# Attention block with a channel gate: shifts turned by fp32r matmuls, ScalarE's queue for residual loads and stores, a new layout of the side work

## The chip, the cores and the metric

The kernel runs on one core of one Trainium2 chip. The metric is device time in microseconds (us) of one execution, all of the batch included. TensorE is called PE, VectorE DVE, ScalarE ACT, GpSimd POOL and SyncE SP, as the profile calls them.

## The reference

Two layers on x of shape 16 x 512 x 32 x 32 (16 images, 512 channels, 1,024 tokens each), all in float32:

```python
xt = x.reshape(B, C, N).transpose(0, 2, 1)
qkv = (xt @ W_qkv + b_qkv).reshape(B, N, 8, 3 * 64)
q, k, v = jnp.split(qkv, 3, axis=-1)
attn = softmax(jnp.einsum('bihd,bjhd->bhij', q, k) * 64 ** -0.5)
res = jnp.einsum('bhij,bjhd->bihd', attn, v).reshape(B, N, 512)
x = (res @ W_out + b_out + xt).transpose(0, 2, 1)

y = relu6(einsum('rc,bc->br', w_guide, mean(x over tokens)))
y = einsum('cr,br->bc', w_fuse, y)
y = relu6((y - bn_mean) * rsqrt(bn_var + 1e-5) * bn_gamma + bn_beta)
out = x + y[:, :, None, None]
```

## The kernel before, in words

**Operands.** Every float32 operand is split into a high part rounded to fp32r and a low part (their difference), so that a product is two or three fp32r matmuls (hi x hi, hi x lo, lo x hi). A matmul has 512 columns, half of an image's tokens. ACT writes the high parts by activations, DVE or POOL the low parts by subtractions.

**Slots.** One image has 8 heads of 16 units each; a unit is a slot, called (head, unit) here, so (3, 8) is unit 8 of head 3. Units 0 to 7 are the first half of the queries, 8 to 15 the second; within a half a unit is one block of 128 keys. In each slot PE issues the two score matmuls of this unit (`scores`, lines 1192 and 1193: q.k and, against `q_shift`, the low parts and the subtracted maximum), the two value matmuls of the unit three slots earlier (`values`, lines 1206 and 1211, `LAG` = 3), and then side work. ACT takes two exponentials of each score block, one rounded (`p_hi`, line 767) and one exact (`p_raw`, line 781). POOL subtracts them into `p_lo` (line 607), DVE adds the exact ones up for the denominator (line 989). Two banks of PSUM hold scores, so the scores of a slot wait until ACT is done with those two slots earlier; three buffers hold `p_raw` and `p_lo`.

**Side work.** Three more banks (`ps_p`) are shared in turn, and each user waits for the engine that empties the bank it gets: the row maxima of the next head (`row_max`, line 1162, 16 per head, read by DVE in line 934), the projection of q and k of later heads (`qk`, line 1130, 12 matmuls in six parts per half head), the denominators (`den`, lines 1218 and 1219), the output projection (`out_proj`, line 1113, three matmuls, added by DVE to `acc` in line 952), and `shift`: the maxima of 4 blocks, a column of 128 x 4 in `top`, turned to rows of 4 x 128 by `nc.tensor.transpose` with the identity (line 1169). ACT negates these into `q_shift` (line 720), and a small DMA brings them to the row where the scores read them (`shift_operand`, line 475, 2 KB).

**DMAs between engines.** SP carries them out in the order in which they are written, each behind its own wait: the copies of k and of the low parts after each `qk` (`spread_high` and `spread_low`, lines 448, 456 and 459), the copy of q (`copy_q`, line 469), `shift_operand`, and for each half head the denominator's row to 128 partitions (line 483), its reciprocal back to DRAM (line 489) and from there to 64 partitions (line 493). With the latter POOL scales the result (`normalise`, line 622). SP also has the two large transfers of an image: the residual, x itself, into the four parts of `acc` (`load_acc`, line 408, 512 KB each) and the stores of the four parts (`store`, line 506) after ACT has added the gate (`add_gate`, line 700, 128 x 1,024). ACT's queue loads x for the next image (`load_x`).

**Where the order is set.** By tables of numbers at the head of the file: at which slots each kind of work is issued on all engines (`QK_AT`, `MAX_AT`, `DEN`, `RCP`, `JOIN`, `X_AT`, ...; a number over 15 is in the next head), and `SEAM`, a list for the stretch between two images, in which v of the next image is projected (`v`, line 1149) between the last values of one image and the first maxima of the next. The last output projection, the gate and the stores of an image (`tail`) run beside heads 0 to 2 of the next. For each item of a slot the engines' loops call their part:

```python
for of, half in due(RCP, h, u):
    spread_rcp(b, of, half)
...
if prev and (h, u) in STORE_AT:
    store(b - 1, STORE_AT[h, u])
if (h, u) in ACC_AT:
    ...
    load_acc(b, m)
```

Of the kernel before, what the change touches and what calls it, by code (L numbers as in the profile page):

```python
# [6 lines left out]
P = 128  # L7
# [26 lines left out]
QK_EARLY_AT = {11: (0,), 12: (1,), 13: (2,), 14: (3,), 15: (4, 5)}  # L34
QK_AT = {i: (1, i) for i in range(QK_PARTS)}
# [6 lines left out]
MAX_AT = {4 + i: i for i in range(12)}  # L42
MAX_LATE_AT = {i: 12 + i for i in range(4)}
SHIFT1_AT, SHIFT0_AT = 5, 13
COPY1_AT, COPY0_AT = 1, 9
# [24 lines left out]
GATE_W_AT, GATE_KEPT_AT = (0, 3), (0, 15)  # L70
# [18 lines left out]
def beside(h, u):  # L89

    items = []
    if u in MAX_LATE_AT:
        items.append(("max", h, MAX_LATE_AT[u]))
    if u in MAX_AT and h + 1 < HEADS:
        items.append(("max", h + 1, MAX_AT[u]))
    if u == SHIFT1_AT:
        items.append(("shift", h, 1))
    if u == SHIFT0_AT and h + 1 < HEADS:
        items.append(("shift", h + 1, 0))
    if u in QK_AT and h + 1 < HEADS:  # L100
        items.append(("qk", h + 1, *QK_AT[u]))
# [27 lines left out]
def side_order():  # L129


    for g in [*range(FIRST, STEPS), None, *range(FIRST)]:
        if g is None:
            yield None
            for item in SEAM:
                if item[0] in ("max", "shift"):
                    yield (item[0], 0, *(item[1:] or (0,)))
                if item[0] == "den":
                    yield ("den", HEADS - 1, 1)
                if item == ("qk", 1):  # L140
# [6 lines left out]
        if h + 1 == HEADS and u in QK_EARLY_AT:  # L147
            yield from (("qk", 0, 0, part) for part in QK_EARLY_AT[u])
# [48 lines left out]
def attention_block_kernel(nc, x, w_qkv, b_qkv, w_out, b_out, w_guide, w_fuse, gamma, beta, mean, var, out):  # L197
# [4 lines left out]
    with ExitStack() as ctx:  # L202
# [35 lines left out]
        top = sb("top", [P, 2, KT])  # L238
        ident = sb("ident", [P, P])
# [28 lines left out]
        consts_done = sem("consts_done")  # L268
        tr_ps = sem("tr_ps")
# [97 lines left out]
        guide_raw, fuse_raw = res[:, 0, :], res[:, 1, :]  # L367
        guide_t = gate_w[:, 0, :].rearrange("p (k r) -> p k r", k=CK)
# [36 lines left out]
        def _(sp):  # L405
            def load_acc(b, m):

                sp.dma_start(acc[:, m, :], x_v[b][:, m, :]).then_inc(acc_loaded[m], 16)

# [94 lines left out]
            def store(b, m):  # L504
                sp.wait_ge(y_done, b * CK + m + 1)
                sp.dma_start(out_v[b][:, m, :], acc[:, m, :]).then_inc(stored[m], 16)

            def attention(b, first, end, prev):
                for g in range(first, end):
# [19 lines left out]
                    if prev and (h, u) in STORE_AT:  # L529
                        store(b - 1, STORE_AT[h, u])  # L530
                    if (h, u) in ACC_AT:
                        m = ACC_AT[h, u]
                        if prev:
                            sp.wait_ge(stored[m], b * 16)
                        elif m == 0:

                            sp.wait_ge(w_lo_done, CK + 1)
                            sp.wait_ge(b_ps, 1)
                        load_acc(b, m)
# [33 lines left out]
            for m in range(CK):  # L573
                store(BATCH - 1, m)
            for m in range(CK):
                sp.wait_ge(stored[m], BATCH * 16)
# [3 lines left out]
        def _(pool):  # L580

            nc.gpsimd.memset(ident[:, :], 0.0).then_inc(consts_done, 1)
# [4 lines left out]
            nc.gpsimd.affine_select(out=ident[:, :], in_=ident[:, :], compare_op=ALU.not_equal, fill=1.0,  # L587
# [79 lines left out]
        def _(act):  # L667
# [34 lines left out]

            def qk(b, h, half):
# [136 lines left out]
            act.wait_ge(consts_done, 4)  # L840
            seam(0, 0, False)
# [241 lines left out]
        def _(pe):  # L1083
            mm = nc.tensor.matmul

            def set_up(what):
                bank = side_bank(("set_up", what))
                free(("set_up", what))
                if what in ("guide", "fuse"):
# [3 lines left out]
                    for k in range(CK):  # L1093
                        done = nc.tensor.transpose(bank[:, k * P:(k + 1) * P], raw[:, k * P:(k + 1) * P], ident[:, :])
# [178 lines left out]
            def attention(b, first, end, prev, has_next):  # L1273
                xs = 0
                for g in range(first, end):
# [9 lines left out]
                    if has_next and h + 1 == HEADS and u in QK_EARLY_AT:  # L1285
                        for part in QK_EARLY_AT[u]:
# [33 lines left out]
            pe.wait_ge(consts_done, 4)  # L1320
            pe.wait_ge(vec_loaded, 16 * 8)
# [53 lines left out]
```

## Time and profile before

| | |
|---|---|
| median of 3 runs | 4472.16 us (4466.95 to 4480.25) |
| the profiled execution | 4460.62 us, of which the span from first to last instruction is 4458.8 us |
| PE busy | 4147.0 us, 93% of the span |
| DVE busy | 3527.1 us, 79% |
| POOL busy | 3169.0 us, 71% |
| ACT busy | 3166.5 us, 71% |
| DMA traffic | 322.81 MB, 72 GB/s on the mean |

The busy share of an engine is an average over the whole span. A row of waits says which engine sat idle before which instruction, what ended the idle time, and how long it was in total; a row of the timeline gives the start of an instruction, its duration, and in brackets the idle time before it with what ended it. A matmul's duration is its whole way through the array; in a stream the next one starts long before it is over, so the pace is read from start to start.

### The profile page before, as it was taken

To read this page: it belongs to the slowest core of one execution; us is meant where nothing else is said; L and a number is where in the kernel's file an instruction comes from. 1 tells how busy PE (TensorE), PEld (TensorE's weight loads), DVE (VectorE), ACT (ScalarE), POOL (GpSimd) and SP (SyncE) were. 2 spreads that over 40 slices of the span, in tenths; PEclk is the share of its full clock that TensorE was granted. 3 is DMA by queue.
4 is the path that set the end of the run, shared out by engine and by line. 5 is a ranking of instruction groups with operands and counts; after the bars stand their busy time and mean duration, and the time that the engine had idled before them with its cause. 6 is when DMAs were issued, how large, how long until landed. Compare 5 with 4: busy or idle time off the path is not lost.

```text
span 4458.8 us, 79782 instructions
## 1 busy us (share of the span) xinstructions
PE 4147.0 (93%) x17448; PEld 3206.9 (72%) x17448; DVE 3527.1 (79%) x6097; ACT 3166.5 (71%) x5893; POOL 3169.0 (71%) x2504
## 2 busy tenths in 40 slices
PE   7999999999999999999999999999999999999997
PEld 5777777777777777777777777777777777777775
DVE  6878878788787887878878788787887878788786
ACT  5767767678676786767767677676776767777676
POOL 3867867678676785767867678676786767767676
PEclk9999999999999999999999999999999999999998
DMA  3323223232232322323223232232322323232231
GB/s 102 71 61 93 58 55 95 63 87 59 60 89 66 86 57 66 83 66 89 61 65 79 62 93 63 66 79 57 95 60 71 81 57 88 64 77 73 60 86 50
DMA packets 243790, 322.81 MB, mean 72 GB/s; under 512 B 107952, under 2 KB 109488, under 8 KB 243248
## 3 DMA queue, kind: packets, MB, share of 16 engines
q1 hardware_dynamic: 225968, 285.37, 25.4%
q10 hardware_dynamic: 17280, 31.46, 2.2%
q8 instruction: 187, 3.06, 0.3%
q14 instruction: 355, 2.91, 0.3%
HBM read 113.26 MB, written 34.60 MB: 33 GB/s over the span
## 4 chain that ended last, share of the span: by engine, by line
PE 61%; DMA 12%; DVE 10%; issue 8%; ACT 6%; SPq 1%; POOL 1%; DVEq 1%; ACTq 0%; POOLq 0%
PE ps_p L1130 11%; PE ps_p L1162 8%; PE ps_s L1192 8%; PE ps_s L1193 7%; PE ps_o L1211 7%; PE ps_o L1206 7%; PE ps_p L1113 6%; DMA k_twice<-q_both 4%; PE ps_s L1149 4%; DMA q_shift<-q_shift 3%; DVE top_half L934 3%; ACT p_raw L781 3%; DVE ps_t L989 2%; DVE acc L952 2%; DMA rcp_dram<-rcp_sp 1%
## 5 line engine op out<-in xcount | busy, mean ns | idle before, releaser
L607 POOL TENSOR_TENSOR p_lo<-p_raw,p_hi 128x512 fp32r<-128x512 f32 x1792 | 2289.7, 1291 | 822.4 <-ACT p_raw L781 779.9
L934 DVE TENSOR_REDUCE top_half<-ps_p 128x1 f32<-128x512 f32 x2048 | 1407.2, 687 | 482.4 <-PE ps_p L1162 468.3
L767 ACT ACTIVATE p_hi<-ps_s 128x512 fp32r<-128x512 f32 x2048 | 1223.8, 598 | 664.5 <-PE ps_s L1193 633.9
L989 DVE TENSOR_TENSOR ps_t<-ps_t,p_raw 128x512 f32<-128x512 f32 x1536 | 1062.3, 692 | 83.7 <-ACT p_raw L781 75.0
L781 ACT ACTIVATE p_raw<-ps_s 128x512 f32<-128x512 f32 x1792 | 1067.2, 596 | 2.3 <-POOL p_lo L607 1.1
L1192 PE MATMUL ps_s<-q_both,k_twice 128*128 128x512 f32 x2048 | 825.6, 403 | 121.1 <-DMA q_shift<-q_shift 92.1
L1162 PE MATMUL ps_p<-k_twice,q_both 128*128 128x512 f32 x2048 | 843.3, 412 | 97.9 <-DMA q_both<-qk_low 30.5
L1211 PE MATMUL ps_o<-p_lo,vv 128*128 128x512 f32 x2048 | 819.7, 400 | 28.3 <-POOL p_lo L607 27.8
L1206 PE MATMUL ps_o<-p_hi,vv 128*128 128x512 f32 x2048 | 818.8, 400 | 0.0
L1193 PE MATMUL ps_s<-q_shift,k_low 65*128 65x512 f32 x2048 | 817.5, 399 | 0.0
L1162 PEld LDWEIGHTS ps_p<-k_twice,q_both 128*128 128x128 f32 x2048 | 389.3, 190 | 313.1 <-DVE acc L952 98.6
L1192 PEld LDWEIGHTS ps_s<-q_both,k_twice 128*128 128x128 f32 x2048 | 388.5, 190 | 252.4 <-issue 76.8
L622 POOL TENSOR_TENSOR res<-res,side 64x512 f32<-64x512 f32 x256 | 329.4, 1287 | 275.8 <-DMA side<-rcp_dram 259.8
L1211 PEld LDWEIGHTS ps_o<-p_lo,vv 128*128 128x128 f32 x2048 | 392.6, 192 | 140.7 <-POOL p_lo L607 54.5
L1206 PEld LDWEIGHTS ps_o<-p_hi,vv 128*128 128x128 f32 x2048 | 392.3, 192 | 86.4
L1193 PEld LDWEIGHTS ps_s<-q_shift,k_low 65*128 65x128 f32 x2048 | 389.3, 190 | 78.5
L1130 PE MATMUL ps_p<-x_hi,wqkv_hi 128*128 128x512 f32 x1024 | 402.2, 393 | 26.5 <-DVE wqkv_lo L882 25.9
L1130 PE MATMUL ps_p<-x_lo,wqkv_hi 128*128 128x512 f32 x1024 | 418.7, 409 | 0.0
L1130 PE MATMUL ps_p<-x_hi,wqkv_lo 128*128 128x512 f32 x1024 | 402.4, 393 | 0.0
L613 POOL TENSOR_TENSOR sum_lo<-p_sum,sum_hi 128x512 fp32r<-128x512 f32 x256 | 331.3, 1294 | 68.5 <-ACT sum_hi L729 68.5
L921 DVE SCALAR_TENSOR_TENSOR qk_low<-ps_p,b_qk,q_both 128x512 fp32r<-128x512 f32 x256 | 191.4, 748 | 133.2 <-ACT q_both L707 133.1
L712 ACT ACTIVATE vv<-ps_s 128x512 fp32r<-128x512 f32 x128 | 76.5, 598 | 284.0 <-PE ps_s L1149 283.2
(105 smaller groups left out, 5433.1 us busy)
## 6 DMA issues: line engine op xcount, KB each, us to landing
k_twice<-q_both SPq DMA_DIRECT2D x512, 128.0 KB, 2.3
acc<-in_x_dram SPq DMA_DIRECT2D x66, 512.0 KB, 6.2
k_low<-qk_low SPq DMA_DIRECT2D x256, 128.0 KB, 2.3
q_both<-qk_low SPq DMA_DIRECT2D x256, 128.0 KB, 2.2
q_shift<-q_both SPq DMA_DIRECT2D x256, 128.0 KB
side<-rcp_dram SPq DMA_DIRECT2D x256, 128.0 KB, 3.3
out_dram<-acc SPq DMA_DIRECT2D x64, 512.0 KB, 2.9
gate_w<-in_x_dram ACTq DMA_DIRECT2D x75, 256.0 KB, 2.8
```

Of the source, the lines that this page charges most:

```text
L607: nc.gpsimd.tensor_tensor(out=p_lo[:, g % LO_BUFS, :], in0=p_raw[:, g % RAW_BUFS, :], in1=p_hi[:, g % HI_BUFS, :].bitcast(F32), op=ALU.sub ...
L613: nc.gpsimd.tensor_tensor(out=sum_lo[:, :], in0=p_sum[:, :], in1=sum_hi[:, :].bitcast(F32), op=ALU.subtract).then_inc(sum_lo_done, 1)
L767: nc.scalar.activation(p_hi[:, g % HI_BUFS, :], ps_s[:, g % SCORE_BANKS, :], ACT.Exp, scale=SCALE).then_inc(p_hi_done, 1)
L781: nc.scalar.activation(raw, ps_s[:, g % SCORE_BANKS, :], ACT.Exp, scale=SCALE).then_inc(p_raw_done, 1)
L934: nc.vector.tensor_reduce(out=top_half[:, 4 * half + block, kh:kh + 1], in_=side_bank(("max", h, i)), op=ALU.max, axis=AX_X).then_inc(max_ ...
L989: nc.vector.tensor_tensor(out=p_sum[:, :] if kt == KT - 1 else ps_t[:, :], in0=ps_t[:, :], in1=p_raw[:, g % RAW_BUFS, :], op=ALU.add).then ...
L1130: done = mm(side_bank(("qk", h, half)), *terms[i], start=(i == 0), stop=(i == len(terms) - 1))
L1162: mm(side_bank(("max", h, i)), q_both[:, h % 2, first:first + P], k_twice[:, h % 2, half_cols[kh]], start=True, stop=True).then_inc(max_ps, 1)
L1192: mm(to, k_twice[:, h % 2, keys], q_both[:, h % 2, half_cols[half]], start=True, stop=False)
L1193: mm(to, k_low[0:DK + 1, h % 2, keys], q_shift[0:DK + 1, half, :], start=False, stop=True).then_inc(score_ps, 1)
L1206: mm(to, vv[:, kt, h, :], p_hi[:, g % HI_BUFS, :], start=(kt == 0), stop=False)
L1211: mm(to, vv[:, kt, h, :], p_lo[:, g % LO_BUFS, :], start=False, stop=(kt == KT - 1)).then_inc(pv_ps, 1)
```

## The change

- `shift`: the transpose is replaced by a matmul of `top` with the identity, both now of type fp32r. `ident` is built in other memory (`ident_raw`) and rounded by ACT into `ident`; PE waits for that (`ident_done`) before its first matmul.
- `store` and `load_acc` are issued by ACT instead of SP, at other slots; `add_gate` moves too.
- The tables and `SEAM` are written anew. The number of matmuls, exponentials, additions and transfers stays as it was.

```diff
-QK_EARLY_AT = {11: (0,), 12: (1,), 13: (2,), 14: (3,), 15: (4, 5)}
-QK_AT = {i: (1, i) for i in range(QK_PARTS)}
+QK_EARLY_AT = {11: (0, 1, 2,), 12: (3,), 15: (4, 5,)}
+QK_LAST_AT = {9: (0,), 10: (1,), 11: (2,), 14: (3, 4,), 15: (5,)}
+QK_AT = {0: (0, 1,), 2: (2,), 3: (3,), 4: (4,), 5: (5,)}
-COPY1_AT, COPY0_AT = 1, 9
+COPY1_AT, COPY0_AT = 1, 10
-OUT_AT |= {(7, u): (2, m // 4, m % 4) for m, u in enumerate((0, 1, 2, 5, 6, 8, 9, 10))}
-TAIL_OUT_AT = {(h, u): (PAIRS - 1, h, m) for h in range(2) for m, u in enumerate((7, 8, 9, 10))}
+             (2, 0): ((7, 0), (7, 1), (7, 2), (7, 6)), (2, 1): ((7, 7), (7, 8), (7, 10), (7, 12))}
+TAIL_SLOTS = {(3, 0): ((0, 7), (0, 8), (0, 9), (0, 10)), (3, 1): ((1, 7), (1, 8), (1, 10), (1, 11))}
-SUM_SPLIT, DEN, RCP = (9, 18), (12, 22), (15, 25)
-BOTTOM, JOIN, NORM, RES = (15, 19), (16, 20), (19, 29), (23, 32)
-X_LOAD_AT = {6: (7, 8, 13), 7: (0, 7)}
-X_AT = {6: (11, 14), 7: (3, 7)}
+SUM_SPLIT = (10, 16)
+DEN = (12, 22)
+RCP = (14, 25)
+BOTTOM = (15, 18)
+JOIN = (16, 22)
+NORM = (19, 29)
+RES = (23, 34)
+X_LOAD_AT = {6: (9, 11, 13,), 7: (0, 8,)}
+X_AT = {6: (11, 14,), 7: (5, 7,)}
-GATE_AT = {(1, 13): ("gate1",), (2, 0): ("gate2",)}
-ADD_GATE_AT = {(2, 3): 0, (2, 6): 1, (2, 9): 2, (2, 12): 3}
-STORE_AT = {(2, 4): 0, (2, 7): 1, (2, 10): 2, (2, 13): 3}
-ACC_AT = {(2, 15): 0, (3, 0): 1, (3, 1): 2, (3, 2): 3}
+GATE_AT = {(1, 14): ("gate1",), (2, 0): ("gate2",)}
+ADD_GATE_AT = {(2, 1): 0, (2, 2): 1, (2, 10): 2, (2, 13): 3}
+STORE_AT = {(2, 4): 0, (2, 6): 1, (2, 11): 2, (2, 13): 3}
+ACC_AT = {(2, 7): 0, (2, 11): 1, (3, 0): 2, (3, 2): 3}
...
-        ("max", 3), ("qk", 1), ("v", 4, 0), ("v", 4, 1), ("max", 4), ("v", 5, 0), ("max", 5), ("v", 5, 1), ("max", 6),
-        ("v", 6, 0), ("max", 7), ("v", 6, 1), ("max", 8), ("qk early",), ("shift",), ("max", 9), ("v", 7, 0),
-        ("max", 10), ("v", 7, 1), ("max", 11)]
+        ("v", 3, 1), ("max", 3), ("qk", 1), ("v", 4, 0), ("v", 4, 1), ("v", 5, 0), ("max", 4), ("max", 5),
+        ("qk early",), ("max", 6), ("v", 5, 1), ("max", 7), ("v", 6, 0), ("v", 6, 1), ("max", 8), ("max", 9),
+        ("shift",), ("v", 7, 0), ("max", 10), ("v", 7, 1), ("max", 11)]
...
+            def store(b, m):
+                act.wait_ge(y_done, b * CK + m + 1)
+                act.dma_start(out_v[b][:, m, :], acc[:, m, :]).then_inc(stored[m], 16)
+
+            def load_acc(b, m, prev):
+                if prev:
+                    act.wait_ge(stored[m], b * 16)
...
+                act.dma_start(acc[:, m, :], x_v[b][:, m, :]).then_inc(acc_loaded[m], 16)
...
             act.wait_ge(consts_done, 4)
+            nc.scalar.activation(ident[:, :], ident_raw, ACT.Copy).then_inc(ident_done, 1)
             seam(0, 0, False)
...
-                nc.tensor.transpose(side_bank(("shift", h, half))[0:4, 0:P], top[:, h % 2, 4 * half:4 * half + 4],
-                                    ident[:, :]).then_inc(shift_ps, 1)
+                mm(side_bank(("shift", h, half))[0:4, 0:P], top[:, h % 2, 4 * half:4 * half + 4], ident[:, :],
+                   start=True, stop=True).then_inc(shift_ps, 1)
...
             pe.wait_ge(consts_done, 4)
+            pe.wait_ge(ident_done, 1)
             pe.wait_ge(vec_loaded, 16 * 8)
```

Three places show what the tables do. First PE in the seam, before (`ident,top` is the shift, `k_twice,q_both` a row maximum, `wqkv,x_hi` into `ps_s` the projection of v, into `ps_p` that of q and k):

```order
L1130 MATMUL ps_p<-x_lo,wqkv_hi 128x512
L1130 MATMUL ps_p<-x_hi,wqkv_lo 128x512
L1169 MATMUL ps_p<-ident,top 4x128
L1162 MATMUL ps_p<-k_twice,q_both 128x512
L1149 MATMUL ps_s<-wqkv_hi,x_hi 128x512
```

and with the change:

```order
L1158 MATMUL ps_s<-wqkv_hi,x_lo 128x512
L1171 MATMUL ps_p<-k_twice,q_both 128x512 x2
L1178 MATMUL ps_p<-ident,top 4x128
L1158 MATMUL ps_s<-wqkv_hi,x_hi 128x512
L1158 MATMUL ps_s<-wqkv_lo,x_hi 128x512
```

The shift stood right behind the projection of q and k for head 1, whose copies SP issues first; now 22 matmuls (4 maxima and 18 of v) lie between the two.

Second, SP beside heads 2 and 3, before:

```order
L448 DMA k_twice<-q_both 64x512 x2
L456 DMA k_low<-qk_low 64x512
L459 DMA q_both<-qk_low 64x512
L489 DMA rcp_dram<-rcp_sp 128x4
L493 DMA side<-rcp_dram 64x512
L408 DMA acc<-in_x_dram 128x1024 x2
L469 DMA q_shift<-q_both 64x512
L408 DMA acc<-in_x_dram 128x1024 x2
L475 DMA q_shift<-q_shift 1x4x128
```

and with the change:

```order
L495 DMA rcp_dram<-rcp_sp 128x4
L499 DMA side<-rcp_dram 64x512
L454 DMA k_twice<-q_both 64x512 x2
L462 DMA k_low<-qk_low 64x512
L465 DMA q_both<-qk_low 64x512
L475 DMA q_shift<-q_both 64x512
L481 DMA q_shift<-q_shift 1x4x128
```

The four loads of `acc` are gone from in front of the shift's row, and the reciprocal's way stands ahead of the copies of k in place of behind them.

Third, ACT beside head 2 around the first row of `acc`, before (`L767` and `L781` are the pair of exponentials of one slot, `L739` copies a result out of PSUM, `L764` and `L779` are register arithmetic):

```order
L739 ACTIVATE side<-ps_o 64x512
L700 ACTIVATE acc<-acc,y 128x1024
L764 REGISTER_ALU
L767 ACTIVATE p_hi<-ps_s 128x512
L779 REGISTER_ALU
L781 ACTIVATE p_raw<-ps_s 128x512
L764 REGISTER_ALU
L767 ACTIVATE p_hi<-ps_s 128x512
```

and with the change:

```order
L687 ACTIVATE acc<-acc,y 128x1024
L764 REGISTER_ALU
L767 ACTIVATE p_hi<-ps_s 128x512
L781 ACTIVATE p_raw<-ps_s 128x512
L739 ACTIVATE side<-ps_o 64x512
L687 ACTIVATE acc<-acc,y 128x1024
L764 REGISTER_ALU
L767 ACTIVATE p_hi<-ps_s 128x512
```

Two gate additions (`L700` before, `L687` now), each of a whole part, now follow one another with one pair of exponentials and one copy between them; before, the second stood three slots behind the first.

## Rows read from the trace of the kernel before

**Rows 1.** The page, busy time, share and instructions of each engine.
```profile
PE 4147.0 (93%) x17448; PEld 3206.9 (72%) x17448; DVE 3527.1 (79%) x6097; ACT 3166.5 (71%) x5893; POOL 3169.0 (71%) x2504
```

**Rows 2.** Waits of PE: us in total, times, longest us.
```profile
PE ps_s L1192 <- DMA q_shift<-q_shift: 92.1, 46, 3.7
PE ps_p L1162 <- DMA q_both<-qk_low: 30.5, 15, 2.6
PE ps_p L1162 <- DVE acc L952: 30.3, 79, 0.8
PE ps_o L1211 <- POOL p_lo L607: 27.8, 32, 1.9
...
PE ps_p L1162 <- DMA k_twice<-q_both: 23.3, 33, 1.0
PE ps_s L1192 <- ACT p_raw L781: 19.9, 46, 0.5
...
PE ps_p L1162 <- DVE qk_low L921: 10.8, 14, 1.3
```

**Rows 3.** PE's timeline, start of slot (3, 8), image 7.
```profile
2088.88 0.47 PE L1192 MATMUL ps_s<-q_both,k_twice 128*128 128x512 f32 x1 [3.71 <-DMA q_shift<-q_shift]
```

**Rows 4.** SP's timeline in the three slots before.
```profile
2080.39 0.96 SPq L408 DMA_DIRECT2D acc<-in_x_dram  x2
2081.78 0.66 SPq L475 DMA_DIRECT2D q_shift<-q_shift  x1
```

**Rows 5.** Windows: us; busy (count) PE, PEld, DVE, ACT, POOL; PEclk, DMA, GB/s.
```profile
2082.00:2084.00 2.00, 2.00 (x10) 1.46 (x9) 2.00 (x5) 2.00 (x5) 2.00 (x3) 1.00 1.11 311
...
2090.00:2092.00 2.00, 2.00 (x6) 1.61 (x5) 0.91 (x2) 0.90 (x2) 0.00 (x0) 0.50 0.36 76
```

**Rows 6.** The core's span and mean granted clock.
```profile
core 0: 4458.8 us, clock 0.985
```

**Rows 7.** Timeline at a seam's end, up to slot (0, 0), image 7.
```profile
1979.45 0.27 ACT L720 ACTIVATE q_shift<-ps_p 4x128 fp32r<-4x128 f32 x1
...
1982.83 0.66 SPq L475 DMA_DIRECT2D q_shift<-q_shift  x1
...
1984.73 0.47 PE L1192 MATMUL ps_s<-q_both,k_twice 128*128 128x512 f32 x1 [2.23 <-DMA q_shift<-q_shift]
```

**Rows 8.** Timeline of slots (6, 3) to (6, 7), SP and POOL.
```profile
2170.34 0.46 SPq L459 DMA_DIRECT2D q_both<-qk_low  x1
...
2170.84 0.58 SPq L489 DMA_DIRECT2D rcp_dram<-rcp_sp  x1
...
2177.15 1.29 POOL L622 TENSOR_TENSOR res<-res,side 64x512 f32<-64x512 f32 x1 [2.33 <-DMA side<-rcp_dram]
```

**Rows 9.** PE's timeline around one shift.
```profile
2007.00 0.27 PE L1169 MATMUL ps_p<-ident,top 128*4 128x128 f32 x1
...
2007.34 0.40 PE L1130 MATMUL ps_p<-x_hi,wqkv_lo 128*128 128x512 f32 x1
2007.58 0.40 PE L1192 MATMUL ps_s<-q_both,k_twice 128*128 128x512 f32 x1
```

**Rows 10.** ACT's groups of instructions (line, tiles): busy us, mean ns, idle before.
```profile
L700 ACT ACTIVATE acc<-acc,y 128x1024 f32<-128x1024 f32 x64 | 73.1, 1147 | 12.0 <-DVE y L1048 11.6
```

**Rows 11.** ACT's timeline around slot (2, 5): start of two pairs of exponentials.
```profile
2052.05 0.60 ACT L767 ACTIVATE p_hi<-ps_s 128x512 fp32r<-128x512 f32 x1
...
2053.03 0.60 ACT L767 ACTIVATE p_hi<-ps_s 128x512 fp32r<-128x512 f32 x1
```

**Rows 12.** DMA issues: KB each, median us from issue to landing.
```profile
acc<-in_x_dram SPq DMA_DIRECT2D x66, 512.0 KB, 6.2
...
out_dram<-acc SPq DMA_DIRECT2D x64, 512.0 KB, 2.9
```

**Rows 13.** Timeline of the start: PE's first matmul, ACT's rounding of the output weights.
```profile
25.87 0.77 PE L1130 MATMUL ps_p<-x_hi,wqkv_hi 128*128 128x512 f32 x1 [25.87 <-DVE wqkv_lo L882]
...
27.97 1.91 ACT L837 ACTIVATE wout_hi<-acc 128x2048 fp32r<-128x2048 f32 x1 [2.59 <-DMA acc<-in_L_conv_W_out_dram]
```

More of the change, by code:

```diff
@@ L41 @@
 MAX_UNITS = 2 * KT
-MAX_AT = {4 + i: i for i in range(12)}
-MAX_LATE_AT = {i: 12 + i for i in range(4)}
+MAX_AT = {4: (0,), 5: (1,), 6: (2,), 7: (3,), 8: (4,), 9: (5,), 10: (6,), 11: (7,), 12: (8,), 13: (9,), 14: (10,), 15: (11,)}
+MAX_LATE_AT = {0: (12,), 1: (13,), 2: (14,), 3: (15,)}
 SHIFT1_AT, SHIFT0_AT = 5, 13
-COPY1_AT, COPY0_AT = 1, 9
-OUT_AT = {(h, u): (*of, m) for h, of in {3: (0, 0), 4: (0, 1), 5: (1, 0), 6: (1, 1)}.items()
-          for m, u in enumerate((7, 8, 9, 10))}
-OUT_AT |= {(7, u): (2, m // 4, m % 4) for m, u in enumerate((0, 1, 2, 5, 6, 8, 9, 10))}
@@ L70 @@
-GATE_W_AT, GATE_KEPT_AT = (0, 3), (0, 15)
+COPY1_AT, COPY0_AT = 1, 10
+OUT_SLOTS = {(0, 0): ((3, 7), (3, 8), (3, 9), (3, 10)), (0, 1): ((4, 7), (4, 8), (4, 9), (4, 10)),
+             (1, 0): ((5, 7), (5, 8), (5, 9), (5, 10)), (1, 1): ((6, 7), (6, 8), (6, 9), (6, 10)),
+             (2, 0): ((7, 0), (7, 1), (7, 2), (7, 6)), (2, 1): ((7, 7), (7, 8), (7, 10), (7, 12))}
+TAIL_SLOTS = {(3, 0): ((0, 7), (0, 8), (0, 9), (0, 10)), (3, 1): ((1, 7), (1, 8), (1, 10), (1, 11))}
+OUT_AT, TAIL_OUT_AT = ({at: (*of, m) for of in slots for m, at in enumerate(slots[of])}
+                       for slots in (OUT_SLOTS, TAIL_SLOTS))
@@ L92, in beside @@
     if u in MAX_LATE_AT:
-        items.append(("max", h, MAX_LATE_AT[u]))
+        items += [("max", h, i) for i in MAX_LATE_AT[u]]
     if u in MAX_AT and h + 1 < HEADS:
-        items.append(("max", h + 1, MAX_AT[u]))
+        items += [("max", h + 1, i) for i in MAX_AT[u]]
     if u == SHIFT1_AT:
@@ L100, in beside @@
     if u in QK_AT and h + 1 < HEADS:
-        items.append(("qk", h + 1, *QK_AT[u]))
+        items += [("qk", h + 1, 1, part) for part in QK_AT[u]]
     if u in QK_EARLY_AT and h + 2 < HEADS:
@@ L146, in side_order @@
         yield from beside(h, u)
-        if h + 1 == HEADS and u in QK_EARLY_AT:
-            yield from (("qk", 0, 0, part) for part in QK_EARLY_AT[u])
+        if h + 1 == HEADS and u in QK_LAST_AT:
+            yield from (("qk", 0, 0, part) for part in QK_LAST_AT[u])
         if u in X_AT.get(h, ()):
@@ L237, in attention_block_kernel @@
         top_half = sb("top_half", [P, KT, 2])
-        top = sb("top", [P, 2, KT])
-        ident = sb("ident", [P, P])
+        top = sb("top", [P, 2, KT], F32R)
+        ident = sb("ident", [P, P], F32R)
         ones = sb("ones", [P, P], F32R)
@@ L268, in attention_block_kernel @@
         consts_done = sem("consts_done")
+        ident_done = sem("ident_done")
         tr_ps = sem("tr_ps")
@@ L502, in load_gate_w @@
                 sp.dma_start(gate_w[:, :, :], gate_dram).then_inc(gate_in, 16)
-            def store(b, m):
-                sp.wait_ge(y_done, b * CK + m + 1)
-                sp.dma_start(out_v[b][:, m, :], acc[:, m, :]).then_inc(stored[m], 16)
             def attention(b, first, end, prev):
@@ L528, in attention @@
                         keep_gate_w()
[L529 to L539, printed above, removed]
             def seam(b):
@@ L572, in _ @@
             spread_rcp(BATCH - 1, HEADS - 1, 1)
[L573 to L576, printed above, removed]
         @block.gpsimd
         def _(pool):
-            nc.gpsimd.memset(ident[:, :], 0.0).then_inc(consts_done, 1)
+            nc.gpsimd.memset(ident_raw, 0.0).then_inc(consts_done, 1)
             nc.gpsimd.memset(ones[:, :].bitcast(F32), 1.0).then_inc(consts_done, 1)
@@ L701, in add_gate @@
                                      bias=y2[:, 3, m:m + 1]).then_inc(y_done, 1)
+            def store(b, m):
[4 more added lines that the diff above has]
+                    act.wait_ge(stored[m], b * 16)
+                elif m == 0:
+                    act.wait_ge(w_lo_done, CK + 1)
+                    act.wait_ge(b_ps, 1)
+                act.dma_start(acc[:, m, :], x_v[b][:, m, :]).then_inc(acc_loaded[m], 16)
             def qk(b, h, half):
@@ L797, in attention @@
                         add_gate(b - 1, ADD_GATE_AT[h, u])
+                    if prev and (h, u) in STORE_AT:
+                        store(b - 1, STORE_AT[h, u])
+                    if (h, u) in ACC_AT:
+                        load_acc(b, ACC_AT[h, u], prev)
                     if has_next and u in X_AT.get(h, ()):
@@ L854, in _ @@
                 add_gate(BATCH - 1, m)
+                store(BATCH - 1, m)
+            for m in range(CK):
+                act.wait_ge(stored[m], BATCH * 16)
         @block.vector
@@ L1093, in set_up @@
                     for k in range(CK):
-                        done = nc.tensor.transpose(bank[:, k * P:(k + 1) * P], raw[:, k * P:(k + 1) * P], ident[:, :])
+                        done = nc.tensor.transpose(bank[:, k * P:(k + 1) * P], raw[:, k * P:(k + 1) * P],
+                                                   ident[:, :].bitcast(F32))
                     done.then_inc(tr_ps, 1)
@@ L1284, in attention @@
                             shared(item, b)
-                    if has_next and h + 1 == HEADS and u in QK_EARLY_AT:
-                        for part in QK_EARLY_AT[u]:
+                    if has_next and h + 1 == HEADS and u in QK_LAST_AT:
+                        for part in QK_LAST_AT[u]:
                             shared(("qk", 0, 0, part), b + 1)
```

10 lines of the change are left out of this document (5 added, 5 removed).

## The prediction

> **What bounds the kernel now.** The page's busy times come first: PE works 93% of the span, no other engine more than 79% [rows 1]. So what counts is the 7% in which PE stands, and what its clock is meanwhile. The second view is therefore the waits of PE, sorted by what ended each [rows 2]; the reader should see that seven kinds make up 235 us, each with few and long or many and short waits. The timeline then gives the place of the long ones, and windows around it show the clock.
>
> The longest comes at slot (3, 8): PE waits 3.71 us for the maxima's row before the first scores of the second half [rows 3]. That row is a copy of 2 KB. SP issued it at 2081.78, right behind four loads of `acc` of 512 KB that begin at 2080.39 [rows 4], and while they flow the DMA engines move 311 GB/s; the row's scores start 7.1 us after its issue. After the wait the granted clock is 0.50 of full speed, the lower of its two levels (1.2 GHz), and PE starts 6 matmuls in 2 us where it started 10 before [rows 5]. On the mean the clock is 0.985 [rows 6], so 0.015 x 4458.8 / 0.5 = 134 us ran at 1.2 GHz.
>
> The second long wait is at slot (0, 0): ACT had the row ready at 1979.72 (1979.45 + 0.27), SP issued its copy only at 1982.83, behind the copies for head 1 that precede it in SP's order, and PE came 1.90 us after the issue, having waited 2.23 [rows 7]. The third is POOL's: at (6, 3) the reciprocal's copy stands behind `spread_low`, which SP reaches at 2170.34; issued at 2170.84, its round trip over DRAM keeps `normalise` waiting 2.33 us until 2177.15, and POOL's next `p_lo` are late for PE's values [rows 8].
>
> **The change part by part,** against the profiled execution (4460.6; the median of the runs is 11.5 us above it). 15 images have a predecessor or a successor, so I count 15.
>
> *Long waits for the row.* The loads leave SP's queue and spread over slots (2, 7) to (3, 2), so no four stand in front of the row; in the seam 22 matmuls (5 us at 0.23) lie between the projection whose copies block SP and the shift, more than the 3.1 us of lateness. I take 82 of the 92.1 us of [rows 2]; the third place (7, 0) stays. Bounds 40 and 92.
>
> *Clock.* At 1.2 GHz a microsecond does 6 tenths of the matmuls [rows 5], so 134 us cost at most 54. The start has its own share, and shorter waits may still precede a low clock: I take 35; bounds 0 and 54.
>
> *POOL.* `RCP` at unit 14 puts the reciprocal ahead of the copies. 24 of the 27.8 us of `p_lo` go; bounds 10 and 28.
>
> *Maxima.* The wait for `k_twice` is at most 1.0 and sits at the seam's fifth maximum in each of 15 seams; 18 matmuls in place of 12 now precede it, 6 x 0.23 = 1.4 us more: minus 15 of 23.3. The waits for `acc` stand mostly at unit 12 of heads 3 to 6, where four matmuls were moved in just ahead: minus 20 of 30.3; with `JOIN` moved, DVE has more work in units 6 to 9, which may hand some back. The one for `qk_low` follows from slot (3, 8): minus 8 of 10.8. The bounds are nothing and the whole row for each. At the seam's first maximum 30 instead of 36 matmuls precede it and the wait of 2.0 (30.5 in all) stays as it is; the missing six could add 1.4 each, 21 us.
>
> *The shift itself.* A transpose takes 0.34 us from its start to that of the next matmul, where a matmul of 512 columns takes 0.24 [rows 9]; between such, about 0.11 is the transpose's cost, of which its 128 columns are 0.06 at the pace of fp32r. As a plain fp32r matmul I price it at 0.06: 256 x 0.05 = 13 us. Bounds: 31 (it costs nothing) and minus 28, four passes in place of one. The trace has no fp32r matmul of 128 columns; the row it is nearest to is the 512-column one. The Trainium skill speaks against this edit: "TensorE: Matmul & The Clock Gate", section Terms, calls the transpose mode of a matmul 4x faster for FP32. By that rule the sum would be 41 us higher; that 512 columns of fp32r pass in 0.24 us does not agree with four passes for that type.
>
> *ACT.* The gate additions take 1.147 us each and the first two now stand in slots (2, 1) and (2, 2) [rows 10]; a pair of exponentials takes 0.98 [rows 11]. With one copy of 0.6 between, ACT needs 2 x 0.98 + 2 x 1.15 + 0.6 = 4.9 us for slots in which PE has 12 matmuls, 2.8 us. Two banks of scores, the long slot (2, 0) before, and a spare of 0.6 a slot afterwards take up part; I count 1.4 us per image, 21 in all (bounds 0 and 32, 15 x 2.1). Such a wait is new in `p_raw`, 19.9 now.
>
> *ACT's queue.* It now issues 64 stores and 64 loads. An issue occupies ACT's sequencer alone; the loads wait for the landing of the store before: 2.9 us at the median, and the load takes 6.2 [rows 12]. The store of a part stands three slots or more ahead of its load, over 5 us, so I count nothing. What covers this is that gap: if stores land later than it, ACT stands, and the exponentials behind the wait with it (rival A).
>
> *Smaller.* Slots 13 and 14 of each head lose two matmuls, and the row for unit 0 comes that much closer to its use: 6 heads x 15 x 0.09 = 8 us lost (bounds 0 and 20). Rests that only show themselves when the larger waits are gone, above all DVE in units 9 to 11, where its 1.8 us per slot stands against PE's 1.84: 20 us lost, a guess between 0 and 40. At the start PE's first matmul came at 25.87; now it waits for the rounded identity, which ACT makes only after its copy that ends at 27.97 + 1.91 = 29.88 [rows 13]: 4 us lost, once (bounds 0 and 5).
>
> **Sum.** 82 + 35 + 24 + 15 + 20 + 8 + 13 = 197 gained; 21 + 8 + 20 + 4 = 53 lost; 144 net. 4460.6 - 144 = 4316.6; with the median's 11.5 above, **4328**.
>
> **Rivals.**
>
> *A, ACT jams itself (slower).* In ACT's in-order queue each load's wait for its store comes ahead of the exponentials. If a store, which now shares the queue with loads and x, takes as long as a load (6.2 in place of 2.9), each of four loads can hold ACT 3.3 us: 13.2 per image, 198 in all: 4328 + 198 = 4526. It turns into a loss from 144/15 = 9.6 us per image. For it: ACT feeds PE with two banks only. Against it: five microseconds of gap.
>
> *B, the shift is four passes.* 4328 + 41 = 4369. Against: [rows 9].
>
> *C, the row is still crowded.* The copies of 2 KB to 128 KB and the loads end on the same DMA engines, whoever issues them. Then the loads in (3, 0) and (3, 2) slow the copies for (3, 8) and (4, 1) as before, and half of the first kind of wait at (3, 8) and of the clock stays, with some of `qk_low`: 28 + 18 + 14 = 60, 4388. For it: the 311 GB/s of [rows 5]. Against: two loads in place of four, and five slots earlier. The Trainium skill, "DMA: Bandwidth & Descriptors", section Issuing engines are not separate DMA queues, states that transfers from several engines run on the same 16 and only issue time is saved; by it alone the time would be C's.
>
> *D, it does not do what it says.* PE's waits go and others of nearly the same size take their place, since ACT and DVE are near their limit within heads 2 and 3 to 7: then only the start of a difference is left, 4455. For it: DVE at 79% on the mean [rows 1]. Against: the long waits are each of one cause.
>
> **How the numbers follow.** The forecast has 0.60, A 0.08, B 0.06, C 0.16, D 0.10. The median of a kernel like this can be told from no change by about 0.3%, 13 us. Faster: 0.60 + 0.06 + 0.16 + 0.05 (D's better half) = 0.87; same 0.05; slower 0.08. The range: below, the clock at 54, the row at 92, the shift at 31, all of `acc` and `p_lo`, and half of the losses make 87 more together; I stop at 4250. Above, it takes in B and C with a margin for unfound waits: 4425. A and most of D are outside, with the ends of the others some 0.2.
>
> **What would show it.** Right: PE's waits for `q_shift` under 15 us, `p_lo` under 5, `k_twice` under 10, `acc` near 10, `qk_low` near 3; mean clock at 0.99 or above; new waits for `p_raw`, in head 2 above all, of some 40 us; `q_both` at the seam's first maximum still about 30; the matmul behind a shift 0.06 to 0.07 after it; first matmul near 30.1. Wrong: ACT idle for `stored` (A); over 0.2 us behind each shift (B); a wait of over 1.5 us at (3, 8) with a clock of 0.5 behind it (C); a sum of PE's waits that stays over 200 us under other names (D).

## The result and the profile after

The changed kernel takes 4443.34 us at the median of 5 runs (4438.02 to 4444.28), beside 4466.95 for the kernel before (5 runs; 4472.16 is the median of the first three). The ratio of the runs is 0.9935 (95% interval 0.9921 to 0.9949), 0.65% faster; the two medians by themselves give 0.9947, which lies within the interval. A later comparison on another chip gave 0.9921 (0.9898 to 0.9945). Forecast were 4328 and a range of 4250 to 4425; the sign was right, the size five to six times too large (144 us forecast; 23.6 measured between these medians, 28.8 from the 4472.16 that the forecast started at), and the time lies outside the range. The profiled execution's span went from 4458.8 to 4441.4 us.

PE's waits in the changed kernel (us in total, times, longest), as in [rows 2], and the page's row of busy times:

```profile
PE 4154.4 (94%) x17448; PEld 3214.0 (72%) x17448; DVE 3514.4 (79%) x6097; ACT 3157.8 (71%) x5894; POOL 3164.3 (71%) x2504
```

```profile
PE ps_p L1171 <- DMA q_both<-qk_low: 115.7, 48, 4.9
PE ps_p L1139 <- ACT ident L845: 30.1, 1, 30.1
PE ps_s L1201 <- issue: 22.0, 14, 1.9
PE ps_s L1201 <- DMA q_shift<-q_shift: 18.2, 21, 2.2
PE ps_p L1171 <- DVE acc L960: 17.2, 35, 0.8
PE ps_p L1171 <- DVE top_half L942: 14.7, 15, 1.8
PE ps_p L1171 <- DVE y L1056: 14.1, 15, 1.0
PE ps_s L1201 <- ACT p_raw L781: 12.6, 20, 0.7
PE ps_p L1171 <- DMA k_twice<-q_both: 11.5, 28, 1.2
...
PE ps_o L1220 <- POOL p_lo L594: 2.2, 2, 1.7
PE ps_p L1171 <- DVE qk_low L929: 1.4, 6, 0.3
```

`issue` is idle time that ended with nothing that the profile shows. Almost every wait of [rows 2] that was to go is gone: `q_shift` 92.1 to 18.2, `p_lo` 27.8 to 2.2, `k_twice` 23.3 to 11.5, `acc` 30.3 to 17.2, `qk_low` 10.8 to 1.4. Against it stands one that the sum held unchanged: `q_both`, 30.5 to 115.7. It occurs 48 times in place of 15 (the seam alone). The timeline has the largest new place, slot (3, 4) of image 7, where PE wants its first maximum for head 4:

```profile
2062.11 1.18 SPq L454 DMA_DIRECT2D k_twice<-q_both  x2
2062.24 0.38 ACTq L701 DMA_DIRECT2D acc<-in_x_dram  x1
...
2063.34 0.61 SPq L462 DMA_DIRECT2D k_low<-qk_low  x1
...
2064.61 0.37 ACTq L701 DMA_DIRECT2D acc<-in_x_dram  x1
...
2069.43 0.46 SPq L465 DMA_DIRECT2D q_both<-qk_low  x1
...
2071.76 0.79 PE L1171 MATMUL ps_p<-k_twice,q_both 128*128 128x512 f32 x1 [4.04 <-DMA q_both<-qk_low]
```

SP sends three copies of 128 KB for head 4 (`x2` is two of them in one row) and then waits for the first two to land before it may send the fourth, which overwrites part of `q_both`. ACT sends its third load of `acc` 0.13 us behind the first copy and its fourth 1.3 us behind the third copy. The fourth copy leaves 7.3 us after the first; PE stands 4.04 us. The windows (columns as in [rows 5]):

```profile
2066.00:2068.00 2.00, 1.72 (x8) 1.08 (x6) 1.60 (x4) 1.95 (x5) 2.00 (x3) 1.00 1.09 227
2070.00:2072.00 2.00, 0.24 (x1) 0.25 (x2) 0.00 (x0) 0.00 (x0) 2.00 (x2) 0.67 0.60 145
2072.00:2074.00 2.00, 2.00 (x5) 1.57 (x6) 1.30 (x2) 0.00 (x0) 0.34 (x1) 0.50 0.00 0
```

The three copies take 5.9 to 6.7 us from issue to landing, and 4.1 to 7.4 over all images; the same three copies took 2.2 to 2.4 us in every image before. Three copies and two loads are 1.44 MB; at 227 GB/s that is 6.4 us (an estimate), about what the copies take: they end with the loads, not ahead of them. And as after (3, 8) before, the clock is then 0.50 (1.2 GHz): 5 matmuls start in 2 us. The mean clock is lower than in [rows 6], so by the prediction's formula 187 us ran at 1.2 GHz in place of 134. Of these, slots (3, 4) to (3, 6) have 78 us over all images and the seams with the kernel's end 77; before, slots (3, 7) to (3, 9) had 72, the seams with the end 45, and (0, 1) and (0, 2), behind the waits of 2.2 us at (0, 0), 16.

```profile
core 0: 4441.4 us, clock 0.979
```

The span's balance: PE is idle 24.8 us less (the span less the busy time, 287.0 for 311.8), although it starts 4.2 us later, and it is busy 7.4 us longer with the same matmuls: 17.4 us net. In the rows of waits, `q_shift`, `p_lo`, `k_twice`, `acc`, `qk_low` and `p_raw` give 141 us back, while `q_both` takes 85, `issue` at (4, 0) and `y` at (2, 2) 14 each, and the start 4.

### The profile page after: what moved, and what is told of

Read it like the earlier page. It is cut to its first block, busy times and chain, and to the rows that moved or that the text cites. A ratio compares the mean times of both kernels' runs of the same rounds, so it can differ in the third digit from the quotient of the medians.

```text
span 4441.4 us, 79707 instructions
## 1 busy us (share of the span) xinstructions
PE 4154.4 (94%) x17448; PEld 3214.0 (72%) x17448; DVE 3514.4 (79%) x6097; ACT 3157.8 (71%) x5894; POOL 3164.3 (71%) x2504
## 4 chain that ended last, share of the span: by engine, by line
PE 64%; DMA 17%; issue 6%; DVE 4%; ACT 4%; SPq 2%; POOL 2%; ACTq 0%; DVEq 0%; POOLq 0%
PE ps_p L1139 11%; PE ps_p L1171 9%; DMA k_twice<-q_both 7%; PE ps_s L1201 7%; PE ps_s L1202 7%; PE ps_o L1215 7%; PE ps_o L1220 7%; PE ps_p L1122 6%; PE ps_s L1158 6%; DMA q_both<-qk_low 3%; DMA den_sp<-side 3%; DMA rcp_dram<-rcp_sp 2%; ACT p_raw L781 1%; PE ps_p L1227 1%; POOL p_lo L594 1%
## 5 line engine op out<-in xcount | busy, mean ns | idle before, releaser
L767 ACT ACTIVATE p_hi<-ps_s 128x512 fp32r<-128x512 f32 x2048 | 1222.6, 597 | 602.1 <-PE ps_s L1202 551.1
L781 ACT ACTIVATE p_raw<-ps_s 128x512 f32<-128x512 f32 x1792 | 1071.3, 598 | 4.1 <-DVE ps_t L997 4.1
L1171 PE MATMUL ps_p<-k_twice,q_both 128*128 128x512 f32 x2048 | 841.0, 414 | 176.3 <-DMA q_both<-qk_low 115.7
L1201 PEld LDWEIGHTS ps_s<-q_both,k_twice 128*128 128x128 f32 x2048 | 389.9, 190 | 177.3 <-ACT p_raw L781 50.1
L707 ACT ACTIVATE q_both<-ps_p,b_qk 128x512 fp32r<-128x512 f32 x256 | 176.9, 691 | 158.1 <-PE ps_p L1139 155.3
```

Of the source, the lines that this page charges most:

```text
L767: nc.scalar.activation(p_hi[:, g % HI_BUFS, :], ps_s[:, g % SCORE_BANKS, :], ACT.Exp, scale=SCALE).then_inc(p_hi_done, 1)
L781: nc.scalar.activation(raw, ps_s[:, g % SCORE_BANKS, :], ACT.Exp, scale=SCALE).then_inc(p_raw_done, 1)
L1171: mm(side_bank(("max", h, i)), q_both[:, h % 2, first:first + P], k_twice[:, h % 2, half_cols[kh]], start=True, stop=True).then_inc(max_ps, 1)
L1201: mm(to, k_twice[:, h % 2, keys], q_both[:, h % 2, half_cols[half]], start=True, stop=False)
```

## The experiments

The theory after this reading: the loads were moved from one collision into another, as SP's order had held the copies for the next head ahead of them. What held the loads back was SP itself: it issues in the order written and stands still for its own waits (the fourth copy's for the first two, the reciprocal's round trip), and the loads stood behind these. The rivals: ACT is late by the gate and its own queue; the reciprocal's place; the seam. Ratios are to the kernel before, with their 95% intervals. The waits of a slot are sums of the brackets in the timeline's rows.

**One part alone: the shift.** `nc.tensor.transpose(...)` replaced by `mm(...)` in the kernel before, with the rounded identity and its wait.

> The kernel before with the shift alone turned by an fp32r matmul (and the rounded identity that it needs). In both traces the second matmul behind a shift starts 0.34 us after it, whichever form it has: by that the 256 shifts change nothing, and only the later first matmul costs some 4 us (ratio 1.000 to 1.002). The prediction had 13 us gained (with the start, 9 us: ratio 0.998), four passes would be 28 us lost (ratio 1.007).

Measured 0.9996 (0.9986 to 1.0005). A shift in the changed kernel:

```profile
2092.51 0.22 PE L1178 MATMUL ps_p<-ident,top 128*4 128x128 f32 x1
2092.57 0.45 PE L1201 MATMUL ps_s<-q_both,k_twice 128*128 128x512 f32 x1
2092.86 0.39 PE L1202 MATMUL ps_s<-q_shift,k_low 65*128 65x512 f32 x1
```

From the shift's start to that of the second matmul behind it are 0.35 us; before, 0.34 (2007.00 to 2007.34 in [rows 9]). The medians of all 256 are 0.341 before, 0.342 in this run and 0.345 in the changed kernel. The shift's own pass is shorter as a transpose (the next one starts after 0.03 us, now 0.06), but the matmul behind it then takes longer to make room. The edit is worth nothing that can be told from zero.

**The size of the loads.** In both kernels:

```diff
-acc[:, m, :], x_v[b][:, m, :]
+acc[:, m, 0:TOK // 8], x_v[b][:, m, 0:TOK // 8]
```

> The changed kernel with each residual load cut to an eighth of its bytes (the first 128 of 1,024 columns; the rest of the residual is missing). Theory: the loads, now issued by ACT beside SP's copies, crowd these; then the waits at (3, 4) (59 us in all), (2, 12) (18) and part of (3, 0) and (3, 8) (19) go, with the low clock behind (3, 4) (some 25): 95 to 120 us faster than the changed kernel, about 4335. Rival: ACT is late by its gate additions and by the waits of its own queue, and its lateness delays everything behind; then the waits stay, and it is within 20 us of the changed kernel.

> The kernel before with its loads cut to an eighth in the same way. Theory: the wait at (3, 8) (50 us) goes with the low clock behind it (26 to 30) and what follows at (4, 1) (11): 80 to 95 us faster than before, about 4380. If the low clock has another cause than that wait, 50 to 60 us.

Measured 4335.53 us (0.9676, 0.9663 to 0.9689) and 4385.65 us (0.9786, 0.9770 to 0.9802), beside 4481.06 for the kernel before on that chip. Both came out as the theory had them. At (3, 4) 11.4 of 59.5 us stay, at (2, 12) 1.4 of 18.3; in the kernel before, the wait at (3, 8) is gone. ACT still issues every load, so its issuing by itself is not what costs. So the bytes of the loads cost the kernel before 95 us and the changed one 110 to 116 (by its two ratios above), and the change kept that cost while it took away others. Their mean clocks are 0.990 and 0.989.

**The queue alone.** The kernel before with `store` and `load_acc` issued by ACT at the same slots, nothing else (the stores go with the loads; they were not moved by themselves).

> The kernel before with its stores and residual loads issued by ACT at the same slots as before ((2, 15) to (3, 2)), nothing else. If ACT's queue alone makes the loads meet the copies of k at (3, 0) and (3, 1), PE waits for q_both at (3, 4) for 3 us or more in each image, while the wait at (3, 8) falls from 3.7 to under 1: within 0.5% of before (0.995 to 1.005). If it takes the reciprocal ahead of the copies as well, (3, 4) stays under 1.5 us and the kernel gains what (3, 8) gives, 60 to 80 us: ratio 0.982 to 0.987.

Measured 1.0075 (1.0053 to 1.0096): slower, beyond even the range of the first answer. Its waits:

```profile
PE ps_p L1159 <- DMA q_both<-qk_low: 111.5, 33, 5.3
PE ps_s L1189 <- DMA q_shift<-q_shift: 41.8, 30, 2.3
```

(3, 8) is free (`q_shift` has 30 waits, no longer 46), and (3, 4) takes 76.4 us. The change of queue by itself makes the collision: the three copies for head 4 take 4.3 to 8.0 us.

**The queue in the changed kernel.** The loads issued by SP again, once at the slots of before, once at the new ones; stores stay on ACT.

```diff
+                    if (h, u) in ACC_AT:
+                        load_acc(b, ACC_AT[h, u], prev)
...
+                sp.dma_start(acc[:, m, :], x_v[b][:, m, :]).then_inc(acc_loaded[m], 16)
```

> The changed kernel with the residual loads issued by SP again, at the slots of before ((2, 15) to (3, 2)), stores still by ACT. Theory: what costs at (3, 4) is that SP's order no longer holds the copies of k and the low parts ahead of the loads. Then the wait at (3, 4) falls from 4.0 to about 1 us and the one at (2, 12) goes; (3, 8) comes back with 1.5 to 2.8 us: net 50 us faster than the changed kernel, ratio to before 0.982 (0.978 to 0.988). Rival, by which any load in that stretch costs the same wherever it is issued: ratio 0.992 to 0.995, with (3, 8) as large as before, 3.7.

> The changed kernel with the loads issued by SP, but at the new slots ((2, 7), (2, 11), (3, 0), (3, 2)). It tells the queue from the slots. If SP's order is what protects the copies (theory), (3, 4) falls below 1.5 us as with the old slots, while the first two loads still crowd the denominator's copy at (2, 12): ratio 0.980 to 0.984. If the slots decide, it is as slow as the changed kernel, 0.990 to 0.994.

Measured 0.9772 (0.9742 to 0.9801) and 0.9706 (0.9683 to 0.9729); the changed kernel itself, on the second one's chip, 0.9921. Both are faster than the theory had them (0.978 to 0.988, and 0.980 to 0.984), with its mechanism: at (3, 4) 5.3 and 8.0 us stay. The new slots were thus good, the queue was not. SP at the new slots:

```profile
2015.40 1.17 SPq L454 DMA_DIRECT2D k_twice<-q_both  x2
2016.62 0.59 SPq L462 DMA_DIRECT2D k_low<-qk_low  x1
2018.93 0.46 SPq L465 DMA_DIRECT2D q_both<-qk_low  x1
2019.59 0.43 SPq L508 DMA_DIRECT2D acc<-in_x_dram  x1
...
2021.22 0.49 PE L1171 MATMUL ps_p<-k_twice,q_both 128*128 128x512 f32 x1 [0.36 <-DMA q_both<-qk_low]
```

The fourth copy leaves 3.5 us after the first, in place of 7.3, and the load leaves behind it. The wait of PE for `top_half` at (2, 12), too, was a load's. In the changed kernel ACT sends a store at 2041.97 and the first load at 2042.77, SP the denominator's 2 KB at 2044.70. DVE waits for these until 2050.66, and the row maxima that PE's bank waits for stand behind that in DVE's order:

```profile
2050.66 0.18 DVE L967 RECIPROCAL rcp_sp<-den_sp 128x4 f32<-128x4 f32 x1 [3.73 <-DMA den_sp<-side]
```

With SP's order the denominator goes first, and (2, 12) is free (1.1 us). The expectation had left this wait in place, which is part of why it fell short.

**The slots of the loads,** with ACT still issuing: `ACC_AT = {(2, 7): 0, (2, 11): 1, (2, 14): 2, (3, 4): 3}`.

> The changed kernel with ACT still issuing the loads, the third at (2, 14) instead of (3, 0) and the fourth at (3, 4) instead of (3, 2). Theory: no load flows then while the copies of slots (3, 0) and (3, 1) are out; (3, 4) falls from 4.0 to under 1.5 us, the low clock behind it goes, and the fourth load costs up to 1.5 us at (3, 8): 50 to 70 us faster than the changed kernel, ratio to before 0.980. If ACT's issuing itself is the cause, (3, 4) stays: 0.993.

Measured 0.9816 (0.9791 to 0.9842): the ratio is as the theory had it. The copies for head 4 take 2.4 to 3.6 us again, but (3, 4) keeps 26.4 us, more than was expected, since SP issues them late, behind the reciprocal's round trip; (2, 12) keeps all its 17.3.

**The reciprocal's place.** `RCP = (14, 25)` in the kernel before, and `RCP = (15, 25)` in the changed one.

> The kernel before with the reciprocal's way one unit earlier for the first half (14 in place of 15), nothing else. Theory: POOL's p_lo waits (27.8 us) all but go, and at the loop's edge at (4, 0), where the engines meet, SP now arrives later since it stands in the reciprocal's round trip: the wait there grows from 0.5 to 1.6 us in each of 14 images (15 us). Net 10 us faster (ratio 0.998). Rival, by which the edge's wait comes from the seam's or heads' new tables: 24 us faster, the edge unchanged.

> The changed kernel with the reciprocal's way of the first half back at unit 15. Theory: at the loop's edge at (4, 0) SP no longer comes last out of the round trip; the wait there falls from 1.6 to 0.6 us (14 us), while POOL's p_lo waits of heads 3 and 6 come back (up to 24 us) : 0 to 15 us slower than the changed kernel. If the edge's wait has another cause it stays at 1.6 us, and the kernel is 20 us slower or more.

Measured 0.9882 (0.9867 to 0.9897) and 0.9828 (0.9805 to 0.9852). Both of my expectations were wrong. The same step of one unit makes the kernel before 1.2% faster, and undoing it makes the changed kernel 0.9% faster. In the kernel before SP went through the reciprocal's round trip between the copies and the loads; with it gone from there the last two loads leave 2.80 us ahead of the shift's row, in place of 1.39 [rows 4]:

```profile
2065.73 0.96 SPq L408 DMA_DIRECT2D acc<-in_x_dram  x2
2068.53 0.66 SPq L475 DMA_DIRECT2D q_shift<-q_shift  x1
```

So (3, 8) fell from 50.4 to 26.2 us, (3, 4) rose from nothing to 18.0, and `p_lo` fell from 27.8 to 2.5. All waits of PE together fell by only some 15 us of the 35 between the two spans (4458.8 and 4423.9); the rest is PE's busy time (4147.0 to 4128.7) at a mean clock of 0.989 for 0.985. In the changed kernel the round trip ahead of the copies only delays them, into the loads that ACT sends regardless: at unit 15 (3, 4) costs 18.4 us instead of 54.3. The wait at (4, 0), the edge of the program's loop over images, which I had put down to this round trip, did not follow: 9.3 us before with unit 14 (7.7 without), 19.6 in the changed kernel with unit 15 (20.9 without). What the edge waits for is open; it is 8 to 9 us in all kernels built from before, 19 to 22 in all built from the change.

**The seam.** Six matmuls back ahead of the first maximum:

```diff
-("v", 1, 1), ("max", 0), ("v", 2, 0),
+("v", 1, 1), ("v", 2, 0), ("max", 0),
```

> The changed kernel with one item of the seam moved: the six matmuls of v (2, 0) stand ahead of the first maximum again. Theory: the wait for q_both there goes from 3.5 to 2.2 us (15 times: 20 us) and takes half of the low clock behind it along (10 us): ratio to before 0.987. If the low clock stays: 0.989. If what matters there is the copies' landing alone and the order of PE is not: 0.9935.

Measured 0.9855 (0.9829 to 0.9881). The wait for `q_both` at the seam goes from 50.1 to 30.6 us, and the stretch from (7, 8) to the next image is 2.4 us shorter than in the changed kernel on this chip: the 21 us that the prediction named as possible and left out of its sum, and the clock's part.

**The gate additions** at (2, 3) and (2, 5):

> The changed kernel with the first two gate additions at (2, 3) and (2, 5) instead of (2, 1) and (2, 2). Theory: ACT no longer waits for the gate at (2, 2) (1.4 us) and has its spare slots between: the waits for y (14 us) and for p_raw at (2, 5) (11 us) go, some 15 to 20 us faster than the changed kernel, ratio to before 0.990. If these waits come from DVE's chain for the gate and not from ACT, that at (2, 2) stays: ratio 0.992.

Measured 0.9875 (0.9848 to 0.9901). The `p_raw` wait at (2, 5) went (11.0 to 0), the one for `top_half` at (2, 12) more than halved (18.3 to 7.6), and 11.0 us of waits for the shift's row at (3, 0) went too, while the one for y at (2, 2) stayed at 14.1 to 14.3. That one ends with DVE's chain for the gate, as the rival had it, but the kernel gained more than either answer had. Why the wait for y is new is not tested; `gate1` stands one slot later than before.

**Repairs together.** The loads by SP, the seam's item and the gate slots; first with the loads at the slots of before, then at the new ones, then the latter with `RCP = (15, 25)`. The changed kernel ran beside the first.

> The changed kernel itself, unedited, so that the other kernels of this series stand beside it on the same chip. Expected: ratio to before 0.9935 as in the first comparison (0.990 to 0.995), since nothing differs; by the gains of single edits that came out larger than expected (0.9855 and 0.9875), it may be nearer to 0.991.

> The changed kernel with three edits at once: loads issued by SP at the slots of before, six matmuls of v ahead of the seam's first maximum, the first two gate additions at (2, 3) and (2, 5). If the three causes are separate, their gains per image add: 5.9 us (loads) + 2.3 (seam) + 1.2 (the gate's part at the head of 2) = 9.4 of 274.5, 140 us below the changed kernel: ratio to before 0.965. If ones of them hide each other, 0.970 or more.

> The changed kernel with the loads issued by SP at the new slots, the six matmuls ahead of the seam's first maximum and the gate additions at (2, 3) and (2, 5). By the images of the single edits: 267.0 (loads by SP at the new slots) minus 2.3 (seam) minus 1.1 (gate) = 263.6 us per image, ratio to before 0.962 to 0.966, level with the three repairs at the old slots.

> The same as the kernel before it in this series with the reciprocal's way of the first half at unit 15. If the reciprocal at unit 14 hurts only because it makes the copies meet loads issued by ACT, then here, where SP's order holds the loads back, unit 15 gives nothing and brings back the p_lo waits of heads 3 and 6 (28 us): 10 to 25 us slower than with 14. If unit 14 costs by itself, it is faster than with 14.

Measured 0.9921 (0.9898 to 0.9945), 0.9672 (0.9649 to 0.9695), 0.9577 (0.9555 to 0.9598) and 0.9622 (0.9599 to 0.9645). The first is as expected; the second lies between the answer "gains add" (0.965) and the one "they hide each other" (0.970); the third beats its range (0.962 to 0.966); the fourth is 17 us slower than the third, as expected. The third, 4257.46 us beside 4448.75 for the kernel before on that chip, is the fastest; its page, its clock, and its waits:

```profile
PE 4086.1 (96%) x17448; PEld 3178.5 (75%) x17448; DVE 3513.6 (83%) x6097; ACT 3151.7 (74%) x5894; POOL 3167.1 (74%) x2504
```

```profile
core 0: 4257.8 us, clock 0.994
```

```profile
PE ps_p L1171 <- DMA q_both<-qk_low: 37.6, 35, 3.1
PE ps_p L1139 <- ACT ident L845: 31.0, 1, 31.0
PE ps_s L1201 <- issue: 19.6, 14, 1.8
PE ps_p L1171 <- DVE acc L960: 17.3, 34, 0.8
PE ps_p L1171 <- DVE y L1056: 14.3, 15, 1.0
```

PE is busy 61 us less than before (4147.0 in [rows 1]) with the same 17,448 matmuls, at a mean clock of 0.994 for 0.985. Here the reciprocal at unit 15 is slower than at 14, by its returned `p_lo` waits (31.2 us). In the three pairs, then, unit 14 hurts only where nothing holds the loads back.

## Why the prediction was wrong

*The failing step* is "*ACT's queue*. ... so I count nothing", together with "The loads leave SP's queue and spread over slots (2, 7) to (3, 2), so no four stand in front of the row". It priced the loads' move at what stood behind them in SP's queue, and not at what stood ahead of them. Ahead stood the copies for head 4, due at (3, 4), and SP's order kept the loads from them. Taken out of the queue, the loads met them: 59.5 us of waiting at (3, 4), where the sum had nothing, with 78 us at 1.2 GHz behind it, and 18.3 us at (2, 12). The change of queue alone costs 0.75% in the layout of before, where the sum had a gain. The reciprocal at unit 14, which the sum had as a gain of 24 us and no cost, made it worse: it sends the copies later, into the loads, and back at unit 15 the kernel is 0.9% faster and (3, 4) costs 18.4 us. The mechanism is that of rival C (0.16), but not at its place: C had half of (3, 8) staying, and gave 4388; 4443 is beyond it and beyond the range's end.

*The size of this step:* with the loads cut to an eighth the changed kernel stands at 0.9676, and the forecast was 4328 / 4472.16 = 0.968. So the loads' bytes are worth about the whole miss. That the two agree so closely is luck, since other terms were off both ways (below).

*Clock:* 35 us gained were forecast; it went the other way, 53 us more at 1.2 GHz, with the waits at (3, 4) and the seam. That it follows such waits was right: with 7.6 us left at (3, 4) and 28.1 at the seam, the fastest kernel's mean is 0.994. The price of 0.4 us for a microsecond at 1.2 GHz was a little low: matmuls stood 0.43 us apart there for 0.23, by which it is 0.46.

*Long waits for the row:* 82 forecast, 73.9 came; the places at (3, 8) and (0, 0) are free, (7, 0) stayed, and 11.0 us are new at (3, 0) in six images. [rows 4] was read wrongly in one point: its row at 2080.39 is the last two of the four loads; the first two left at 2078.66. *POOL:* 24, and 25.6 came. *Maxima:* 15, 20 and 8 forecast, 11.8, 13.1 and 9.4 came. The seam's first maximum was held at no change, with 21 us named as its bound: 19.6 us came (30.5 to 50.1).

*The shift:* 13 forecast, nothing came. [rows 9] was read wrongly in one word: 0.34 us lead to the second matmul behind the transpose, not the next; the price of 0.11 was right for that, but the new form has the same. The "4x faster for FP32" of the Trainium skill ("TensorE: Matmul & The Clock Gate", Terms) does not show here when a transpose in float32 is set against a plain fp32r matmul of 128 columns: 0.34 us both ways. No run has a plain float32 matmul in its place.

*ACT:* 21 us lost were forecast, as `p_raw` waits. The sum of these fell instead (19.9 to 12.6), since others went. But 11.0 of the 12.6 are new, at (2, 5), and go when the gate additions stand at (2, 3) and (2, 5); so the mechanism was there, at half its price. 14.1 us for y came on top. The load's wait for its store never held ACT (rival A): ACT's list of waits has none that a store ended. *Start:* PE's first matmul began at 30.11, as forecast; the wait at (4, 0) rose by 14.3 us, not foreseen and not explained.

*Rival C and its page.* The Trainium skill ("DMA: Bandwidth & Descriptors", Issuing engines are not separate DMA queues) says that DMAs of several issuing engines run on the same 16 and that another issuer saves only issue time. The runs agree and go further: it can cost (1.0075 for the queue alone), since it gives up the order.

## What to carry to other kernels

A large transfer in an in-order queue has two neighbours: what it delays behind it, and what it is held back from. Before moving it to another queue, list the small copies of the next few microseconds on all queues with their due times, and put the load behind the last one that is due soon. In the kernel with SP's queue and the new slots that was enough: 0.9921 became 0.9706. One such number (a reciprocal's place) can be worth 1.2% one way in one layout and 0.9% the other way in the next, so it is to be tried again after each larger move.

## What the hardware showed that was not expected

A copy of 128 KB lands in 2.3 us by itself, and with two loads of 512 KB issued beside it by another engine it took up to 7.4 us. A copy of 2 KB took 5.9 us instead of 2.0 (SP's issue at 2044.70, DVE's start at 2050.66), with a store and a load of 512 KB under way. Small transfers did not get through ahead of large ones by being on another queue. Nor is it the second queue that slows them: before, SP's copies for head 4's second half, issued from 2082.55 on behind its own four loads, took 5.3 to 8.3 us over the images. What counted was whether both were under way at the same time.

And a wait of PE such as the one at (3, 4) has a price beyond itself, by the clock of 0.50 behind it. Two starts of matmuls behind the wait shown above are 0.43 us apart:

```profile
2072.77 0.63 PE L1139 MATMUL ps_p<-x_hi,wqkv_hi 128*128 128x512 f32 x1
2073.20 0.63 PE L1201 MATMUL ps_s<-q_both,k_twice 128*128 128x512 f32 x1
```

With full clock they stand 0.23 apart. Slots (3, 4) to (3, 6), their waits taken out, last 7.2 us on the mean in the changed kernel and 5.2 in the fastest one.
